# Which head copies GpSimd issues in a fused graph layer and attention kernel: keys instead of queries

## The chip, the cores and the metric

The kernel runs on one core of a Trainium2 chip. The metric is device time in microseconds (us) for one execution, from inputs in device memory to the output in device memory; the median of three runs stands for the kernel.

## The reference

Inputs are `x` (8 batches, 1024 rows, 256 features) and `adj` (1024 x 1024), all float32. A graph layer and an attention layer follow each other, each with a residual and a normalization of the rows:

```
x = layernorm(x + (adj @ x) @ W0 + b0)
q, k, v = x @ Wq + bq, x @ Wk + bk, x @ Wv + bv        # 8 heads of 32 features
scores = q @ k.T / sqrt(32) + (1 - adj) * -1e9
x = layernorm(x + softmax(scores) @ v @ Wo + bo)
```

## The kernel before

`layer_norm_1` computes the graph layer for all eight batches and stores its rows in DRAM. `layer_norm_2`, where the change lies, then takes one batch after another.

**Precision.** Products are made from values split in two parts, high and low. ScalarE writes the high part of the queries and keys of a head group (`qk_high`, L750), VectorE subtracts it from the exact value and writes the low part (`qk_low`, L842). There are two head groups of four heads, and eight such units a batch, counted by the semaphore `qk_lo_ready`: of the first group queries and keys of the first half of the rows, then of the second half. So the queries of the first group are complete at 3, its keys at 4. The first group's queries and keys are staged in one half of the tile `probsT`, which is why the trace names them `q_parts<-probsT` and `k_parts<-probsT`.

**Placing.** The staged layout has head `hh` in partitions 32 `hh` to 32 `hh` + 31. The scores want three parts of a head below one another (high, low, high of the queries against high, high, low of the keys), so that one matmul over 96 partitions sums all three products. `place_head(queue, g, hh, which)` (L619) issues three copies of 128 KB (32 partitions of 4 KB) for one head's queries (`which` 0) or keys (1). A batch has 48 such copies, 24 in each group. Each head has a semaphore for copies issued by SyncE (`parts_placed`) and one for copies issued by GpSimd (`placed_by_pool`); `wait_placed` waits for both, with the counts taken from the list `pool_copies`.

**Who issues.** SyncE's `place` goes over the heads, queries and then keys of each, and leaves out what `pool_copies` names. It waits for `qk_lo_ready` at head 0's queries and again at head 0's keys. GpSimd's `place` issues what `pool_copies` names. SyncE then has the batch's output store (L660, after GpSimd has normalized `h`, L730), the second group's 24 copies, the load of the next residual into `h` (L656) and of the next rows. GpSimd's `place` for the next batch stands at the end of its batch, ahead of the normalization.

**The order of a batch.** A batch has 64 steps (8 heads, 8 tiles of 128 query rows, the four heads of a group in turn). In step `i` TensorE makes the scores (L1042, two matmuls), VectorE adds the mask and takes the row minimum (L876), ScalarE takes the exponential (L798), TensorE transposes it (L1067), ScalarE and VectorE copy it out (L784, L791, L889), and TensorE multiplies by the values (L1088). Steps 0 to 3 are the first that need heads 0 to 3. Between the scores of steps 0 and 1, and after those of step 1, TensorE makes the last two units of the second group's queries and keys (L1002). At the end of a batch TensorE turns the next rows (L979), makes units 0 to 3 (L1002), the values (L1011) and units 4 and 5 (L1002) of the next batch. The first seven batches are a hardware loop on every engine (L1138 on TensorE, L962 on VectorE, L823 on ScalarE, L735 on GpSimd); the eighth stands behind it. Its front work (the units of batch 0) stands ahead of the loop.

Of the kernel before, what the change touches and what calls it, by code (L numbers as in the profile page):

```python
# [39 lines left out]
def build(nc, x, adj, weights, biases, out):  # L40
# [11 lines left out]
    with ExitStack() as whole:  # L52
# [3 lines left out]
        def sem(ctx, name):  # L56
# [24 lines left out]
        layer_norm_1(nc, sb, sem, x, adj, weights, biases, x1_dram, shared,  # L81
                     (B, N, D, NT, DC, HALVES, TPH, GROUPS, SCALE))
        layer_norm_2(nc, sb, sem, x1_dram, out, shared, (B, N, D, NT, DC, HALVES, TPH, HD, HG, GROUPS))


# [373 lines left out]
def layer_norm_2(nc, sb, sem, x1_dram, out, shared, sizes):  # L459
    B, N, D, NT, DC, HALVES, TPH, HD, HG, GROUPS = sizes  # L460
# [3 lines left out]
    QF = GROUPS * 2 * HALVES  # L464
# [16 lines left out]
    with ExitStack() as ctx:  # L481
# [34 lines left out]
        qk_lo_ready = sem(ctx, "qk_lo_ready")  # L516
# [26 lines left out]
        passed = sem(ctx, "passed2")  # L543
# [4 lines left out]
        def staged(g, which):  # L548

            if g == 0:  # L550
                return probsT[:, 1, 2 * which * N:2 * (which + 1) * N].rearrange("p (w n) -> p w n", w=2)
            return x1[:].rearrange("p (w t) d -> p w (t d)", w=2) if which else q1_staged[:]
# [41 lines left out]
        def outputT(g, t):  # L594

            if t == NT - 1:
                return o_last_hi[:, g], o_last_lo[:, g]
            return fT_hi[:, g, t * P:(t + 1) * P], fT_lo[:, g, t * P:(t + 1) * P]
# [8 lines left out]
        late_low = {0: (QF - 3,), 1: (QF - 2, QF - 1)}  # L607


        pool_copies = [(1, 0), (2, 0), (3, 0)]  # L610

        def wait_placed(engine, head, batches):

# [5 lines left out]
        def place_head(queue, g, hh, which):  # L619

            parts, order = ((q_parts, (0, 1, 0)), (k_parts, (0, 0, 1)))[which]
            for r, part in enumerate(order):
                queue.dma_start(parts[r * HD:(r + 1) * HD, HG * g + hh, :].bitcast(F32),  # L623
                                staged(g, which)[hh * HD:(hh + 1) * HD, part, :]) \
                     .then_inc((placed_by_pool if g == 0 and (hh, which) in pool_copies else parts_placed)
                               [HG * g + hh], 16)
# [3 lines left out]
        def at(b, per, n):  # L630

            assert n > 0
            return b * per + n
# [3 lines left out]
        @block.sync  # L637
        def _(sp):
            def place(b, g):

                for hh in range(HG):
                    for which in range(2):
                        if hh == 0:

                            sp.wait_ge(qk_lo_ready, at(b, QF, 4 * g + 3 + which))
                        if g or (hh, which) not in pool_copies:
                            place_head(sp, g, hh, which)

            def load_x1(b):

                for head in range(HG, HEADS):
                    wait_placed(sp, head, b)
                sp.dma_start(x1[:], rows(x1_dram, b)).then_inc(x1_loaded, 16)

            def residual(b):
                sp.dma_start(h[:], rows(x1_dram, b)).then_inc(res_loaded, 16)  # L656

            def result(b):
                sp.wait_ge(normed, b + 1)
                sp.dma_start(rows(out, b), h[:]).then_inc(stored, 16)  # L660

            def batch(b, last):

                place(b + 1, 0)
                result(b)
                place(b + 1, 1)
                sp.wait_ge(stored, 16 * b + 16)
                residual(b + 1)
                if not last:
                    load_x1(b + 2)  # L670

            sp.wait_ge(x1_stored, 16 * B)
            residual(0)
            place(0, 0)
            place(0, 1)
            load_x1(1)
            with sp.Fori(0, B - 2) as b:
                batch(b, False)
            batch(B - 2, True)
            sp.wait_ge(normed, B)  # L680
            sp.dma_start(rows(out, B - 1)[:, 0:POOL_SHARE], h[:, 0:POOL_SHARE]).then_inc(stored, 16)
            sp.wait_ge(normed_by_dve, 1)
            sp.dma_start(rows(out, B - 1)[:, POOL_SHARE:NT], h[:, POOL_SHARE:NT]).then_inc(stored, 16)
            sp.wait_ge(stored, 16 * (B + 1))

        @block.gpsimd
        def _(pool):
            pool.memset(ones[:], 1.0).then_inc(ones_ready, 1)
            pool.wait_ge(ones_ready, 1)

            def place(b):

                for which in range(2):
                    pool.wait_ge(qk_lo_ready, at(b, QF, 3 + which))
                    pool.sem_inc(passed, 1)
                    for hh in range(HG):
                        if (hh, which) in pool_copies:
                            place_head(pool, 0, hh, which)

            def batch(b, last):  # L700
                def widen(s):
                    pool.wait_ge(recip_ready, at(b, SETS, s + 1))
                    if s >= 1:
                        pool.wait_ge(recip_turned, at(b, SETS, s))
                    pool.tensor_tensor(recip_wide[:], recip[:, s, :].rearrange("p (h a) -> p h a", a=1)  # L705
                                       .broadcast_to([P, HG, HD]),
                                       ones[:].rearrange("p (a d) -> p a d", a=1).broadcast_to([P, HG, HD]),
                                       ALU.mult).then_inc(wide_ready, 1)

                def o_low(s):  # L710
                    high, low = outputT(s // NT, s % NT)
                    pool.wait_ge(o_ready, at(b, SETS, s + 1))
                    pool.tensor_tensor(low, o_full[:], high.bitcast(F32), ALU.subtract) \  # L713
                        .then_inc(o_lo_ready, 1)

                for s in range(SETS + 1):
                    if s < SETS:
                        widen(s)
                    if s >= 1:
                        o_low(s - 1)  # L720
                    if s == 2:
                        pool.wait_ge(res_loaded, 16 * b + 16)
                        pool.tensor_tensor(h[:], h[:], b_rows[:, 1:2, :].broadcast_to([P, NT, D]), ALU.add) \
                            .then_inc(res_ready, 1)
                if not last:
                    place(b + 1)
                pool.wait_ge(shift_ready, b + 1)
                pool.sem_inc(passed, 1)
                for t in range(POOL_SHARE if last else NT):
                    ins = pool.tensor_scalar(h[:, t, :], h[:, t, :], rstd[:, t:t + 1], shift[:, t:t + 1],  # L730
                                             ALU.mult, ALU.add)
                ins.then_inc(normed, 1)

            place(0)
            with pool.Fori(0, B - 1) as b:  # L735
                batch(b, False)
            batch(B - 1, True)
# [426 lines left out]
```

## Time and profile before

| | us |
|---|---|
| median of 3 runs | 1556.25 |
| lowest and highest | 1555.77, 1556.92 |
| profiled execution, own time | 1554.06 |
| its span, first to last instruction | 1551.9 |
| TensorE (PE) busy | 1467.3 (95%) |
| VectorE (DVE) busy | 1161.2 (75%) |
| ScalarE (ACT) busy | 1097.1 (71%) |
| GpSimd (POOL) busy | 296.8 (19%) |

The span is taken from one profiled execution; what lies between the span and its own time is outside the instructions. TensorE's granted clock is 0.980 of full speed in the mean. Rows are read with times from the span's start. PE is a matmul on TensorE, PEld the loading of its weights, SP is SyncE; a "q" behind an engine's name marks its sequencer.

### The profile page before, as it was taken

Reading aid. Unit: us, or ns where it says so; the run is one execution under the profiler, and the core shown is the slowest. Engines: PE = TensorE matmul, PEld = TensorE weight load, DVE = VectorE, ACT = ScalarE, POOL = GpSimd, SP = SyncE. Lnnn points to the kernel's source line nnn. Section 1 sums busy time; section 2 is a strip of 40 time slices with the busy share of each in tenths; the row PEclk is TensorE's granted clock in tenths of the full one; section 3 lists DMA queues with packets and bytes.
Section 4 is the critical chain, followed back from the end, with each engine's and each line's share of the span. In section 5 each row is a group of like instructions: output and inputs, shape, how many; then the busy total and the mean of one; then the engine's idle time right before and its main releaser. Section 6 shows DMA issues by size and latency. Waiting matters only on the chain.

```text
span 1551.9 us, 43322 instructions
## 1 busy us (share of the span) xinstructions
PE 1467.3 (95%) x15936; PEld 1230.9 (79%) x15936; DVE 1161.2 (75%) x2420; ACT 1097.1 (71%) x2008; POOL 296.8 (19%) x429
## 2 busy tenths in 40 slices
PE   7999997899989998999899989998999899998996
PEld 6888886688868887888688878887788778887885
DVE  5544344788768886888688858885888688878886
ACT  4221211798769876998599859985998589868995
POOL 6222421010122112211221122102111211122111
PEclk9999998999999999999999999999999999999998
DMA  6113123600081007200630054003500270017000
GB/s 207 55 54 108 55 81 115 157 2 3 2 206 42 2 2 176 72 2 3 150 97 3 2 124 124 2 3 91 156 3 2 64 184 2 2 34 185 2 2 28
DMA packets 64710, 101.08 MB, mean 65 GB/s; under 512 B 7536, under 2 KB 50160, under 8 KB 64496
## 3 DMA queue, kind: packets, MB, share of 16 engines
q1 hardware_dynamic: 61040, 88.76, 21.4%
q0 software_dynamic: 3456, 9.44, 2.8%
q8 instruction: 137, 2.24, 0.6%
q14 instruction: 77, 0.63, 0.1%
HBM read 31.07 MB, written 16.78 MB: 31 GB/s over the span
## 4 chain that ended last, share of the span: by engine, by line
PE 70%; DMA 4%; issue 3%; DVE 3%; SPq 2%; ACT 2%; DVEq 0%; ACTq 0%; POOL 0%
PE psum L1067 26%; PE psum L1042 18%; PE psum L1088 17%; PE psum L1002 4%; DMA k_parts<-probsT 4%; PE psum L1011 3%; SPq L623 2%; DVE psum L876 1%; PE psum L979 1%; PE psum L1074 1%; DVE probsT L889 1%; DVE probsT L842 0%; ACT probsT L750 0%; ACT x L750 0%; ACT probs L798 0%
## 5 line engine op out<-in xcount | busy, mean ns | idle before, releaser
L876 DVE CUSTOM_DVE_ANT_0 psum<-psum,mask 128x1024 f32<-128x1024 f32 x512 | 628.7, 1228 | 168.0 <-PE psum L1042 154.5
L798 ACT ACTIVATE probs<-psum,far 128x1024 f32<-128x1024 f32 x512 | 573.7, 1120 | 72.9 <-DVE far L876 66.0
L1067 PE MATMUL psum<-ident,probs 128*128 128x128 f32 x4096 | 534.0, 273 | 0.5
L1067 PEld LDWEIGHTS psum<-ident,probs 128*128 128x128 f32 x4096 | 472.9, 140 | 69.9 <-ACT probsT L784 11.6
L1042 PE MATMUL psum<-k_parts,q_parts 96*128 96x512 f32 x1024 | 370.6, 443 | 47.1 <-DMA k_parts<-probsT 36.6
L784 ACT ACTIVATE probsT<-psum 128x512 f32<-128x512 f32 x512 | 304.8, 595 | 24.2 <-PE psum L1067 22.9
L1088 PE MATMUL psum<-probsT,v 128*32 128x128 f32 x8192 | 276.7, 276 | 2.4 <-ACT probsT L791 2.4
L889 DVE COPY probsT<-psum 128x512 f32<-128x512 f32 x384 | 260.2, 678 | 0.0
L1088 PEld LDWEIGHTS psum<-probsT,v 128*32 128x32 f32 x8192 | 208.0, 109 | 45.4 <-issue 39.8
L1042 PEld LDWEIGHTS psum<-k_parts,q_parts 96*128 96x128 f32 x1024 | 157.6, 192 | 108.8 <-issue 81.5
L705 POOL TENSOR_TENSOR recip_wide<-recip,ones 128x128 f32<-128x128 f32 x128 | 51.3, 401 | 719.5 <-DVE recip L894 719.5
L410 PE MATMUL psum<-adjT_hi,x_hi 128*128 128x512 f32 x256 | 100.7, 393 | 5.4 <-POOL x_lo L206 5.4
L798 ACT ACTIVATION_READ_ACCUMULATOR probs<-psum,far 128x1 f32 x512 | 103.3, 202 | 0.0
L297 DVE TENSOR_TENSOR fT_lo<-psum,fT_hi 128x512 fp32r<-128x512 f32 x32 | 22.1, 691 | 108.0 <-ACT fT_hi L244 108.0
L244 ACT ACTIVATE fT_hi<-psum 128x512 fp32r<-128x512 f32 x32 | 19.1, 598 | 117.5 <-PE psum L410 117.5
L410 PE MATMUL psum<-adjT_hi,x_lo 128*128 128x512 f32 x256 | 99.9, 390 | 0.0
L410 PE MATMUL psum<-adjT_lo,x_hi 128*128 128x512 f32 x256 | 99.7, 389 | 0.0
L713 POOL TENSOR_TENSOR fT_lo<-o_full,fT_hi 128x128 fp32r<-128x128 f32 x112 | 51.3, 458 | 241.0 <-DVE fT_hi L903 241.0
L791 ACT ACTIVATE probsT<-psum 128x512 f32<-128x512 f32 x128 | 76.3, 596 | 0.0
L876 DVE DVE_READ_ACCUMULATOR2_ANT far<- 128x1 f32 x512 | 72.6, 142 | 0.0
L1011 PE MATMUL psum<-w_hi,fT_hi 128*128 128x256 f32 x240 | 72.1, 300 | 0.0
L1011 PE MATMUL psum<-w_hi,fT_lo 128*128 128x256 f32 x240 | 67.0, 279 | 0.0
(90 smaller groups left out, 1615.2 us busy)
## 6 DMA issues: line engine op xcount, KB each, us to landing
k_parts<-probsT SPq DMA_DIRECT2D x96, 128.0 KB, 4.1
q_parts<-q_staged SPq DMA_DIRECT2D x96, 128.0 KB, 2.5
k_parts<-x SPq DMA_DIRECT2D x96, 128.0 KB, 2.5
q_parts<-probsT POOLq DMA_DIRECT2D x72, 128.0 KB, 5.4
xin<-in_x SPq DMA_DIRECT2D x8, 1024.0 KB, 6.6
x_rows<-h SPq DMA_DIRECT2D x8, 1024.0 KB, 8.8
x<-x_rows SPq DMA_DIRECT2D x8, 1024.0 KB, 8.3
h<-x_rows SPq DMA_DIRECT2D x8, 1024.0 KB, 5.6
```

Source lines behind the costliest of these rows:

```text
L410: ins = pe.matmul(psum[:, c, :], lhsT, rhs, start=(mt == 0 and n == 0), stop=(mt == NT - 1 and n == 2))
L705: pool.tensor_tensor(recip_wide[:], recip[:, s, :].rearrange("p (h a) -> p h a", a=1) .broadcast_to([P, HG, HD]), ones[:].rearrange("p (a ...
L784: act.activation(probsT_of(s)[:, hh, 0:TPH, :].rearrange("p k q -> p (k q)"), psum[:, ring_bank("even", i), :], ACT.Copy).then_inc(act_tak ...
L791: act.activation(probsT_of(s)[:, hh, TPH:NT, :].rearrange("p k q -> p (k q)"), psum[:, ring_bank("odd", i), :], ACT.Copy).then_inc(act_tak ...
L798: act.activation(probs[:, i % 2], slot(i), ACT.Exp, bias=far[:, i:i + 1], scale=-1.0, accum_out=sums[:, i // HG, i % HG:i % HG + 1]).then_ ...
L876: dve.tensor_tensor_reduce(slot(i), slot(i), mask[:, i // HG % NT, :], 1.0, FAR, ALU.add, ALU.min, far[:, i:i + 1]).then_inc(masked, 1)
L889: dve.tensor_copy(probsT_of(s)[:, hh, TPH:NT, :].rearrange("p k q -> p (k q)"), psum[:, ring_bank("odd", i), :]).then_inc(dve_taken, 1)
L1002: ins = pe.matmul(psum[:, qk_banks[f], :], lhsT, rhs, start=(dc == 0 and n == 0), stop=(dc == DC - 1 and n == 2))
L1011: ins = pe.matmul(psum[:, bank, slot_cols], lhsT, rhs, start=(dc == 0 and n == 0), stop=(dc == DC - 1 and n == 2))
L1042: ins = pe.matmul(psum[:, 2 * (i % 2) + half, :], q_parts[0:PARTS * HD, head, qt * P:(qt + 1) * P], k_parts[0:PARTS * HD, head, half * BAN ...
L1067: ins = pe.transpose(psum[:, ring_bank(kind, i), t * P:(t + 1) * P], probs[:, i % 2, kt * P:(kt + 1) * P], ident[:])
L1088: ins = pe.matmul(psum[hh * HD:(hh + 1) * HD, O_BANK, 0:P], v[:, kt, head * HD:(head + 1) * HD], probsT_of(s)[:, hh, kt, :], start=(kt == ...
```

## The change

GpSimd copies the keys of heads 1 to 3 of the first group, and SyncE their queries; before, it was the other way round. GpSimd's `place` now waits for `qk_lo_ready` at 4 of the batch, and once only.

```diff
-        pool_copies = [(1, 0), (2, 0), (3, 0)]
+        pool_copies = [(1, 1), (2, 1), (3, 1)]
...
             def place(b):
 
-                for which in range(2):
-                    pool.wait_ge(qk_lo_ready, at(b, QF, 3 + which))
-                    pool.sem_inc(passed, 1)
-                    for hh in range(HG):
-                        if (hh, which) in pool_copies:
-                            place_head(pool, 0, hh, which)
+                pool.wait_ge(qk_lo_ready, at(b, QF, 4))
+                pool.sem_inc(passed, 1)
+                for hh, which in pool_copies:
+                    place_head(pool, 0, hh, which)
```

SyncE's queue becomes: queries of head 0 (from count 3), keys of head 0 (from count 4), queries of heads 1, 2 and 3. GpSimd's becomes: keys of heads 1, 2 and 3 (from count 4).

## Rows read from the trace of the kernel before

**Rows 1.** The page: the chain by line, and a DMA issue (KB, median us to landing).
```profile
PE psum L1067 26%; PE psum L1042 18%; PE psum L1088 17%; PE psum L1002 4%; DMA k_parts<-probsT 4%; PE psum L1011 3%; SPq L623 2%; DVE psum L876 1%; PE psum L979 1%; PE psum L1074 1%; DVE probsT L889 1%; DVE probsT L842 0%; ACT probsT L750 0%; ACT x L750 0%; ACT probs L798 0%
...
q_parts<-q_staged SPq DMA_DIRECT2D x96, 128.0 KB, 2.5
```

**Rows 2.** Waits of the whole span: us in total, times, longest us.
```profile
PE psum L1042 <- DMA k_parts<-probsT: 36.6, 8, 5.2
```

**Rows 3.** Timeline, 586 to 602 us, VectorE, SyncE, GpSimd: start, us, what.
```profile
586.22 0.75 DVE L842 SCALAR_TENSOR_TENSOR probsT<-psum,b_cols,probsT 128x512 fp32r<-128x512 f32 x1
...
587.68 0.75 DVE L842 SCALAR_TENSOR_TENSOR probsT<-psum,b_cols,probsT 128x512 fp32r<-128x512 f32 x1 [0.16 <-ACT probsT L750]
...
587.00 1.79 SPq L623 DMA_DIRECT2D q_parts<-probsT  x3
588.90 12.79 SPq L623 DMA_DIRECT2D k_parts<-probsT  x12
601.89 0.43 SPq L660 DMA_DIRECT2D out<-h  x1
...
587.57 4.43 POOL L623 DMA_DIRECT2D q_parts<-probsT  x9 [6.80 <-DVE probsT L842]
592.04 4.33 POOL L730 TENSOR_SCALAR h<-h,rstd,shift 128x256 f32<-128x256 f32 x8
```

**Rows 4.** Timeline of the same batch's first scores and first mask addition.
```profile
599.46 1.22 PE L1042 MATMUL psum<-k_parts,q_parts 96*128 96x512 f32 x2 [4.33 <-DMA k_parts<-probsT]
...
600.87 1.23 DVE L876 CUSTOM_DVE_ANT_0 psum<-psum,mask 128x1024 f32<-128x1024 f32 x1 [5.61 <-PE psum L1042]
```

**Rows 5.** Sequencers at the jump: xcount, ns min/median/max, first and last start; first scores.
```profile
L1138 PEldq COMPARE_BRANCH  x1: 6852/6852/6852, 591.7 to 591.7; - x1
L1138 PEldq FUSED_REGOPS  x1: 50/50/50, 598.6 to 598.6; - x1
...
L962 DVEq MOVE  x1: 36/36/36, 599.3 to 599.3; - x1
...
L1138 PEldq COMPARE_BRANCH  x7: 83/7490/8255, 430.5 to 1394.2; - x7
...
L1138 PEldq FUSED_REGOPS  x1: 55/55/55, 438.8 to 438.8; - x1
439.02 1.22 PE L1042 MATMUL psum<-k_parts,q_parts 96*128 96x512 f32 x2 [5.00 <-DMA k_parts<-probsT]
...
L1138 PEldq FUSED_REGOPS  x1: 50/50/50, 1241.3 to 1241.3; - x1
1241.98 0.79 PE L1042 MATMUL psum<-k_parts,q_parts 96*128 96x512 f32 x1 [4.80 <-DMA k_parts<-probsT]
```

**Rows 6.** One issue by itself and its landing; the third key copy in the chain.
```profile
L623 SPq DMA_DIRECT2D k_parts<-probsT x1: 1536/1536/1536, 588.9 to 588.9; - x1
DMA to landing us min/median/max: 6.7/6.7/6.7
...
591.84 7.50 DMA k_parts<-probsT
```

**Rows 7.** Timeline, 264 to 278 us, the first batch.
```profile
264.79 4.56 POOL L623 DMA_DIRECT2D q_parts<-probsT  x9 [10.93 <-DVE probsT L842]
...
264.76 0.75 DVE L842 SCALAR_TENSOR_TENSOR probsT<-psum,b_cols,probsT 128x512 fp32r<-128x512 f32 x1 [0.62 <-ACT probsT L750]
...
277.01 1.22 PE L1042 MATMUL psum<-k_parts,q_parts 96*128 96x512 f32 x2 [4.58 <-DMA k_parts<-probsT]
```

**Rows 8.** Timeline of the last batch's second pair of scores (weight load).
```profile
1402.90 0.30 PEld L1042 LDWEIGHTS psum<-k_parts,q_parts 96*128 96x128 f32 x2 [0.24 <-DMA k_parts<-probsT]
```

**Rows 9.** Windows: us, busy time (and instructions) by engine, granted clock, DMA share, GB/s.
```profile
600.00:602.00 2.00, 2.00 (x6) 1.56 (x5) 1.13 (x1) 1.13 (x1) 0.00 (x0) 0.50 0.81 189
```

## The prediction

> **What bounds the kernel now.** I read the page first: TensorE is the busiest engine and fills most of the chain that ended last, yet 4% of that chain is the DMA entry `k_parts<-probsT`, the placing of keys of the first head group [rows 1]. The list of waits gives its size: TensorE stands 36.6 us, 8 times, once for each batch, before the first scores (L1042) [rows 2]. So the change works at eight boundaries, and I read one, the batch that starts near 599 us, in the timeline.
>
> There VectorE finishes the low half of the queries at 586.97 (586.22 + 0.75) and of the keys at 588.43. SyncE issues head 0's three query copies from 587.00 and from 588.90 twelve key copies (heads 0 to 3). GpSimd starts its nine query copies at 587.57, 0.60 after the queries are done, at 0.49 each, and then normalizes `h` [rows 3]. TensorE has nothing left at 595.13 and begins the scores at 599.46, 4.33 later, when head 0's third key copy lands (591.84 + 7.50 = 599.34) [rows 4, 6].
>
> The wait's label hides a second cause. The sequencer rows show TensorE's jump back to the head of the batch loop (L1138): the branch takes 6.85 us here and 7.5 in the median, and the next instruction stands at 598.6, only 0.9 before the scores. At the first such boundary it is 438.8 against 439.02, at the last 1241.3 against 1241.98. There are six of these; the least of the seven branches, 0.083 us, is the one that ends the loop and isn't taken [rows 5]. So at six of eight boundaries even keys that landed at once would let TensorE start only 0 to 0.8 us sooner (I allow 0.2 from jump to scores, the smallest distance seen). The six sum to 2.5 us. Only the first batch (before the loop) and the last (the branch falls through) have no jump under the wait.
>
> **The change, part by part.** Nothing is added or removed: 24 copies of 128 KB for each batch, nine of them on GpSimd and fifteen on SyncE, before and after. Four things move.
>
> *GpSimd waits for the keys instead of the queries.* It starts at 588.43 + 0.60 = 589.03, 1.46 later. Behind its nine copies on the engine stands only the normalization of `h`, which moves from 592.04 to about 593.5 and ends at 597.8 in place of 596.4. Its only reader is the store that SyncE issues at 601.89, behind its own copies [rows 3]: cost nothing, with 4 us of cover; were the cover gone, 1.46 at most.
>
> *SyncE's queue.* After head 0's keys it holds queries of heads 1 to 3 in place of keys: nine copies for nine, of the same size. No saving, no cost.
>
> *Head 0's keys.* They no longer meet GpSimd's copies from the start. Two bounds for the landing of the third key copy: copies that meet no others land 2.5 after issue in the median [rows 1], so 588.90 + 2 x 0.60 + 2.5 = 592.6; or they follow GpSimd's stream as today, 599.34 + 1.46 = 600.8. Between them I go by the row nearest in kind: today SyncE's fourth copy, issued at 588.90, 1.33 after GpSimd's first, lands after 6.7, at 595.6, which is 8.0 after GpSimd's first [rows 3, 6]. After the change the third key copy is issued at about 590.1, 1.07 after GpSimd's first. So 589.03 + 8.0 = 597.0, an estimate, 2.3 sooner than now.
>
> *Heads 1 to 3.* Two queues must still move 24 copies; only the order changes. At the last boundary the second pair of scores already waits 0.24 for its copies [rows 8], so I expect head 1 to be complete when it is now, within half a microsecond.
>
> The sum, by boundaries:
> - First batch, no jump: GpSimd starts at 264.76 + 0.75 + 0.65 = 266.16 in place of 264.79, head 0 is complete at 266.16 + 8.0 = 274.2, and the scores of 277.01 begin at 274.3 [rows 7]. That is 2.7; head 1's unchanged landing takes some of it back, a faster clock after a shorter idle time could add. I take 2.5 (bounds 0 and 3.2).
> - Six boundaries with the jump: the keys (597.0) are in before the jump ends (598.6), so the gain is the distance to the jump, 2.5 for the six. TensorE works there at a granted clock of 0.50, its 1.2 GHz level, after the idle time [rows 9], and a start that much sooner does more of its work at that level; I take 2.0 (bounds 0 and 2.5 with an unchanged jump).
> - Last batch: between 0 and 2.5, near 0 because the second pair waits for copies as well: 0.3.
>
> Together 4.8 us. The profiled execution took 1554.06, the span plus 2.2 around it, and lies 2.2 under the median of the runs, so 1549.3 on its scale and 1551.5 on the median's. After a boundary the batch is held by TensorE, so I let a gain there reach the end undiminished; SyncE's second group of copies and the load of `h` behind it follow the scores and move along.
>
> **Why the jump may move.** Loading the loop's head again is itself a transfer, and it runs while the 24 copies are under way. The Trainium skill (Runtime: NRT & Kernel Launch, Instruction fetch mechanics) says that a taken branch outside the loaded window must fetch its target by DMA first. The trace agrees: 6.85 us taken against 0.083 not taken [rows 5]. The skill's DMA: Bandwidth & Descriptors (Queues, rings and completion order) has each DMA engine go round robin over the queues; by that a fetch would not stand behind the whole of GpSimd's queue, and the sum would stay at 4.8. Against it, the row of the third key copy shows 7.5 us for what takes 2.5 elsewhere [rows 1, 6].
>
> **Rivals.**
> - *The fetch comes later (slower).* If TensorE's fetch is held until GpSimd's stream has drained, the jump ends 1.46 later at six boundaries: 8.8 less the 2.5 of slack is 6.3 lost, less 2.8 gained in the first and last batch, 3.5 slower: 1559.7. It decides from a delay of 0.9 ((2.5 + 2.8) / 6). For it: the jump varies from 6.85 to 8.3 under the same code, so the copies reach it. Against: the copies are as many, and start as before on SyncE. Chance 0.17.
> - *Head 0's keys land behind GpSimd's last copy again (slower).* Then all eight boundaries lose 1.46: 11.7, 1568.0. Against: the key copies are issued 1.3 to 4.3 us after GpSimd's start today and level with it or 1.1 later then. Chance 0.08.
> - *The change gives nothing:* keys land no sooner, or what head 0 gains head 1 gives back: 1556. Chance 0.12.
> - *The jump gets shorter,* because fewer of GpSimd's copies are queued when TensorE jumps. VectorE's own jump ends at 599.3 and its first mask addition starts at 600.87 [rows 4, 5], so no more than about 1.5 for each boundary: 9 + 2.8 is 11.8 faster, 1544.4. Chance 0.12.
> - *The whole wait goes,* 36.6: 1519.7. The jump speaks against it. Chance 0.03.
>
> **How the numbers follow.** The forecast has the remaining 0.48; its own range is 1547.5 to 1554. About 0.2% (3.1 us) is what a measurement can tell from no change. Three quarters of the forecast lie beyond that (0.36), with the two faster rivals 0.51. Slower: 0.10 of the late fetch and 0.07 of the late keys, 0.17. The rest, 0.32, is no change. The range from 1544 to 1561 holds the forecast, no gain, nearly all of the late fetch and half of the shorter jump, 0.82.
>
> **What would show it.** GpSimd's copies start 0.6 after the keys' low half; SyncE's third key copy lands 5 to 7 us after its issue; in the first batch TensorE's wait falls from 4.58 to about 2; at the six jumps the wait falls by less than 0.8 and the sequencer's next instruction stands right before the scores; the 36.6 become about 31. Wrong if the branches at L1138's place get longer or shorter by a microsecond on average, if head 1's scores start to wait, or if the first batch keeps its 4.58.

## The result, and the profile after

The changed kernel takes 1539.17 us in the median (1538.16 to 1540.55), the kernel before beside it 1556.01: a ratio of 0.9894, 95% interval [0.9882, 0.9907]. The direction was forecast, the size was not: 16.8 us against 4.8, and the time lies below the range. The profiled executions, one of each kernel, took 1554.06 and 1539.64; their spans, 1551.9 and 1537.5, differ by 14.4, and that is the amount to be found in the rows. In the changed kernel's file every line behind the edit has a number lower by two (L1042 is now L1040, L1138 is L1136).

The page of the kernel after, two lines of its chain, answers to [rows 1]:

```profile
PE 72%; issue 5%; DVE 2%; ACT 2%; SPq 1%; DMA 1%; DVEq 0%; ACTq 0%; POOL 0%
PE psum L1065 26%; PE psum L1040 18%; PE psum L1086 17%; PE psum L1009 4%; PE psum L1000 4%; SPq L623 1%; PE psum L977 1%; DVE psum L874 1%; PE psum L1072 1%; DMA q_parts<-probsT 1%; DVE probsT L887 1%; ACT probs L796 1%; DMA k_parts<-probsT 0%; ACT probsT L789 0%; DVE far L874 0%
```

The placing of keys has gone from 4% of the chain to 0%. The list of waits (us in total, times, longest) says what stands before the scores instead, and answers to [rows 2]:

```profile
PE psum L1040 <- issue: 16.3, 6, 3.2
...
PE psum L1040 <- DMA q_parts<-probsT: 6.3, 5, 3.3
...
PE psum L1040 <- DMA k_parts<-probsT: 1.9, 1, 1.9
```

The 36.6 us are now 24.5 over these three lines, 18.2 of them (16.3 + 1.9) before the first scores; the prediction had about 31 there. The six jumps have lost the label of a DMA and carry "issue", time in which the engine waits for nothing that the profile shows: the data are there, and TensorE itself isn't ready. A new line has come: five of the second scores wait for the queries of head 1.

The batch of [rows 3, 4] in the timeline of the kernel after (start, us, what):

```profile
582.98 0.75 DVE L840 SCALAR_TENSOR_TENSOR probsT<-psum,b_cols,probsT 128x512 fp32r<-128x512 f32 x1 [0.16 <-ACT probsT L748]
...
582.30 1.79 SPq L623 DMA_DIRECT2D q_parts<-probsT  x3
584.21 1.90 SPq L623 DMA_DIRECT2D k_parts<-probsT  x3
586.14 11.11 SPq L623 DMA_DIRECT2D q_parts<-probsT  x9
597.45 0.43 SPq L660 DMA_DIRECT2D out<-h  x1
...
584.34 4.42 POOL L623 DMA_DIRECT2D k_parts<-probsT  x9 [8.26 <-DVE probsT L840]
588.79 4.30 POOL L728 TENSOR_SCALAR h<-h,rstd,shift 128x256 f32<-128x256 f32 x8
...
592.99 0.72 PE L1040 MATMUL psum<-k_parts,q_parts 96*128 96x512 f32 x2 [2.56 <-issue]
...
595.70 1.22 PE L1040 MATMUL psum<-k_parts,q_parts 96*128 96x512 f32 x2
...
595.84 1.23 DVE L874 CUSTOM_DVE_ANT_0 psum<-psum,mask 128x1024 f32<-128x1024 f32 x1 [5.28 <-issue]
...
600.13 1.22 DVE L874 CUSTOM_DVE_ANT_0 psum<-psum,mask 128x1024 f32<-128x1024 f32 x1
```

I count from SyncE's first query copy (587.00 before, 582.30 after). GpSimd starts at 2.04 in place of 0.57, 0.61 after the keys' low half (582.98 + 0.75), as forecast. The first scores start at 10.69 in place of 12.46. The sequencer rows of the same jump, and of all seven branches, answer to [rows 5] (times of a branch: min/median/max ns):

```profile
L1136 PEldq COMPARE_BRANCH  x1: 5772/5772/5772, 587.0 to 587.0; - x1
L1136 PEldq FUSED_REGOPS  x1: 50/50/50, 592.8 to 592.8; - x1
...
L960 DVEq MOVE  x1: 36/36/36, 595.5 to 595.5; - x1
...
L1136 PEldq COMPARE_BRANCH  x7: 83/5830/6435, 428.6 to 1378.9; - x7
```

TensorE's branch has become shorter, 7.49 to 5.83 us in the median, and the first scores still start 0.2 after it. The third key copy of head 0 answers to [rows 6] (the issue, its landing in us):

```profile
L623 SPq DMA_DIRECT2D k_parts<-probsT x1: 697/697/697, 585.4 to 585.4; - x1
...
DMA to landing us min/median/max: 5.2/5.2/5.2
```

It lands at 590.6, which is 8.3 after the first query copy; I had estimated 10.0, and before it was 12.34. Over the six boundaries with the jump it lands at 8.2 to 8.8, and before at 12.3 to 13.2.

The first batch (no jump) and the second pair of scores of the last batch answer to [rows 7, 8], from the timeline:

```profile
275.25 0.73 PE L1040 MATMUL psum<-k_parts,q_parts 96*128 96x512 f32 x2 [1.87 <-DMA k_parts<-probsT]
...
1387.97 0.73 PE L1040 MATMUL psum<-k_parts,q_parts 96*128 96x512 f32 x2 [3.33 <-DMA q_parts<-probsT]
```

**Where the 14.4 us are.** From the third mask addition on the batch runs alike, so its time, counted from SyncE's first query copy of the batch, gives each boundary's gain. First batch: 21.17 to 18.22, 2.95 gained. Six boundaries with the jump: 2.91, 2.23, 2.58, 1.77, 1.80 and 2.08, together 13.4. Last batch: 0.72 lost, since its second scores now wait 3.33 for head 1's queries. The sum is 15.6; the first batch began 1.16 later in the execution after, ahead of anything that the change touches, which leaves 14.4. The third mask additions of the batch read and of the first batch, from the timelines (before, before, after; that of the batch read after stands above at 600.13):

```profile
607.05 1.22 DVE L876 CUSTOM_DVE_ANT_0 psum<-psum,mask 128x1024 f32<-128x1024 f32 x1
...
285.34 1.22 DVE L876 CUSTOM_DVE_ANT_0 psum<-psum,mask 128x1024 f32<-128x1024 f32 x1
...
283.55 1.22 DVE L874 CUSTOM_DVE_ANT_0 psum<-psum,mask 128x1024 f32<-128x1024 f32 x1
```

### The profile page after: what moved, and what is told of

It reads as the page before. It is cut to its first block, busy times and chain, and to the rows that moved or that the text cites. A ratio compares the mean times of both kernels' runs of the same rounds, so it can differ in the third digit from the quotient of the medians.

```text
span 1537.5 us, 43307 instructions
## 1 busy us (share of the span) xinstructions
PE 1465.2 (95%) x15936; PEld 1227.1 (80%) x15936; DVE 1160.6 (75%) x2420; ACT 1096.5 (71%) x2008; POOL 295.9 (19%) x429
## 4 chain that ended last, share of the span: by engine, by line
PE 72%; issue 5%; DVE 2%; ACT 2%; SPq 1%; DMA 1%; DVEq 0%; ACTq 0%; POOL 0%
PE psum L1065 26%; PE psum L1040 18%; PE psum L1086 17%; PE psum L1009 4%; PE psum L1000 4%; SPq L623 1%; PE psum L977 1%; DVE psum L874 1%; PE psum L1072 1%; DMA q_parts<-probsT 1%; DVE probsT L887 1%; ACT probs L796 1%; DMA k_parts<-probsT 0%; ACT probsT L789 0%; DVE far L874 0%
## 5 line engine op out<-in xcount | busy, mean ns | idle before, releaser
L1040 PE MATMUL psum<-k_parts,q_parts 96*128 96x512 f32 x1024 | 369.2, 442 | 35.4 <-issue 16.3
L1040 PEld LDWEIGHTS psum<-k_parts,q_parts 96*128 96x128 f32 x1024 | 155.4, 191 | 100.3 <-issue 72.0
```

The lines of the kernel that those rows point to most:

```text
L1040: ins = pe.matmul(psum[:, 2 * (i % 2) + half, :], q_parts[0:PARTS * HD, head, qt * P:(qt + 1) * P], k_parts[0:PARTS * HD, head, half * BAN ...
```

## The experiments

Times are medians, ratios are to the kernel before. Each edit is to the kernel named, "before" or "after"; a "branch" is that of TensorE, in the median of its seven, and a time "at" some number of us is counted from the batch's first query copy. A theory of the shorter branch came first: GpSimd's copies that stand in the DMA queues ahead of TensorE's fetch hold it up, and the change leaves fewer of them issued when TensorE jumps. It jumps 4.1 us after GpSimd's first copy before (591.7 against 587.57) and 2.7 after (587.0 against 584.34).

**1. Queries, but started late** (after). Is it the start or the operand?

```diff
-        pool_copies = [(1, 1), (2, 1), (3, 1)]
+        pool_copies = [(1, 0), (2, 0), (3, 0)]
```

> GpSimd keeps the queries of heads 1 to 3, as in the kernel before, but starts them only when the keys are ready, as in the kernel after. Theory of the start: what gained the 16 us is only that GpSimd's nine copies start about 1.5 us later, so that head 0's copies and TensorE's jump find less in front of them; then this kernel is as fast as the one after, 1536 to 1543 us, and TensorE's branch takes about 5.8 us in the median. Rival, the operand: it counts that SyncE has queries and GpSimd keys; then the time stays at 1550 to 1556 us.

1539.66, 0.9914 [0.989, 0.9937], the time of the change, with a branch of 5.73 us. So which of the two GpSimd copies makes no difference; that it waits for the keys does.

**2. SyncE alone** (after). GpSimd copies nothing.

```diff
-        pool_copies = [(1, 1), (2, 1), (3, 1)]
+        pool_copies = []
```

> SyncE issues all 24 copies of the first group, GpSimd none. Theory of the stream: GpSimd's copies stand in the way of the heads that are wanted first; without them head 1 is complete about 9.5 us after the first query copy is issued (13.3 in the kernel after), the copies land in the order of the heads, TensorE's branch gets shorter than 5.8 us, and the time is 1526 to 1536 us. Rival, the second queue is needed: 24 issues of 0.6 us on one queue bring head 3 later than now, steps 2 and 3 wait for it, and the time is 1540 to 1550 us.

1548.05, 0.9959 [0.9943, 0.9974]. The branch falls to 3.39 and the first scores come at about 8.3, but the fourth scores wait for head 3 (first query copy at 581.77). The timeline:

```profile
601.00 1.22 PE L1040 MATMUL psum<-k_parts,q_parts 96*128 96x512 f32 x2 [2.48 <-DMA k_parts<-probsT]
```

The theory is right on the branch, the rival on the time: with one queue the last head comes too late. SyncE issues its last copy of the group 16.5 us after the first here, and 13.9 in the kernel after.

**3 and 4. TensorE's jump taken out** (3: of before, 4: of after). The batch loop of TensorE alone is written out; the other engines keep theirs.

```diff
-            with pe.Fori(0, B - 1) as b:
+            for b in range(B - 1):
```

> The kernel before with TensorE's batch loop written out. Theory that its first scores waited for two things of the same length, the jump and head 0's third key copy: without the jump they start right at that landing, 0 to 1 us sooner at six boundaries, 1549 to 1555 us. Rival, the jump alone: a gain of 2 us and more at each, 1537 to 1544 us.

1547.82, 0.9965 [0.995, 0.998], between the two expectations. The chain and the timeline of this kernel at the batch whose first query copy is issued at 584.18:

```profile
588.94 6.45 DMA k_parts<-probsT
...
595.43 1.22 PE L1042 MATMUL psum<-k_parts,q_parts 96*128 96x512 f32 x2 [2.91 <-DMA k_parts<-probsT]
```

The scores start when the third key copy lands (588.94 + 6.45 = 595.39), at 11.2. The landing has come 0.6 to 1.9 sooner over the six boundaries: TensorE's fetch had held head 0's keys as the copies held the fetch. In the kernel before, the third key copy lands behind the fourth at all six (12.34 and 11.75 in the batch read); without TensorE's jump it does so at one.

> The kernel after with TensorE's batch loop written out, so that TensorE doesn't jump; VectorE and ScalarE still do. Theory that the jumps still bound the kernel after, TensorE's first: the first scores come up to 2.4 us sooner at six boundaries, and up to 10 us are gained, 1529 to 1535 us. Theory that head 1's copies bind there: first scores sooner, second scores unmoved, 1536 to 1540 us.

1538.57, 0.9897 [0.9876, 0.9917]: nothing beyond the change. The timeline (first query copy at 582.40):

```profile
591.11 0.73 PE L1040 MATMUL psum<-k_parts,q_parts 96*128 96x512 f32 x2 [0.58 <-DMA k_parts<-probsT]
...
595.53 0.73 PE L1040 MATMUL psum<-k_parts,q_parts 96*128 96x512 f32 x2 [2.31 <-DMA q_parts<-probsT]
...
595.83 1.23 DVE L874 CUSTOM_DVE_ANT_0 psum<-psum,mask 128x1024 f32<-128x1024 f32 x1 [5.16 <-issue]
```

The first scores are 2 us sooner (8.7), and the second hardly move (13.1, 13.4 with the jump): they wait for head 1's queries. VectorE's first mask addition waits for its own jump, as in the kernel after.

**5. No jumps after** (after). The loops of TensorE, VectorE and ScalarE are written out, each as in 3.

```diff
-            with dve.Fori(0, B - 1) as b:
+            for b in range(B - 1):
```

> The kernel after with the batch loops of TensorE, VectorE and ScalarE written out. Theory that the jumps bound it: 1525 to 1533 us. Theory that head 1's copies bind: the second scores still start right when head 1's last copy lands, 13 to 13.6 us after the first query copy is issued, as at the last boundary of the kernel after, which has no jump; 1535 to 1540 us.

1527.74, 0.9824 [0.9801, 0.9846]. First scores at 8.2, second at 12.7, still for head 1's queries, as its timeline shows (first query copy at 581.10):

```profile
593.79 0.73 PE L1040 MATMUL psum<-k_parts,q_parts 96*128 96x512 f32 x2 [2.41 <-DMA q_parts<-probsT]
```

With 4 this says that in the changed kernel TensorE's jump costs nothing as long as VectorE and ScalarE jump as well: 11 us go only when theirs go too.

**6 and 7. GpSimd normalizes first** (after). Its copies come some 8 us after SyncE's first. In 7 they are, besides, of the last heads (the keys of head 2 and both of head 3).

```diff
-                if not last:
-                    place(b + 1)
...
                 ins.then_inc(normed, 1)
+                if not last:
+                    place(b + 1)
```

> The kernel after, but in the loop GpSimd normalizes h first and then copies the keys of heads 1 to 3, so that its copies start about 8 us after the first query copy in place of 2. Theory of the depth (TensorE's fetch takes the longer, the more of GpSimd's copies stand queued when it jumps): the branch takes 3.5 to 4.2 us as with SyncE alone, the first scores start near 8.5 us, the second near 11.5, and the time is 1520 to 1533 us. Rival: any copies that keep the DMA engines busy hold the fetch alike, so the branch stays at 5.5 to 6 us; or the keys of heads 2 and 3 now come too late and what the first scores gain is lost there; 1536 to 1548 us.

1551.13, 0.9983 [0.9971, 0.9996]. The branch falls to 3.95, right for the theory of the copies in front; but the time lies above both expectations. Head 1 now comes late, and in the batch read the second scores wait as long as the first did before. The timeline (first query copy at 582.13):

```profile
597.67 1.22 PE L1040 MATMUL psum<-k_parts,q_parts 96*128 96x512 f32 x2 [4.38 <-DMA k_parts<-probsT]
```

```diff
-        pool_copies = [(1, 1), (2, 1), (3, 1)]
+        pool_copies = [(2, 1), (3, 0), (3, 1)]
```

> As the one that normalizes first, but GpSimd has the keys of head 2 and both of head 3, and SyncE all of heads 0 and 1 and the queries of head 2. Theory of the depth and of the order of the heads: head 1 is complete at 10 to 11 us, head 3 at 16 to 17, and the time is 1518 to 1530 us, at or below the one that normalizes first. Rival: heads 2 and 3 come too late and hold steps 2 and 3; 1534 to 1545 us.

1555.69, 1.0014 [1.0, 1.0028], again above both expectations: the branch is 3.97, and in the batch that starts at 586.41 the wait has gone on to the third scores, 3.15 there. Nine copies that start at 8 us come too late for the heads that they serve, 1 to 3 in run 6, 2 and 3 in run 7; a late start is no gain by itself.

**8 and 9. Fewer copies, as early as before** (before). GpSimd copies the queries of head 3 alone, then of heads 2 and 3, from the queries' completion.

```diff
-        pool_copies = [(1, 0), (2, 0), (3, 0)]
+        pool_copies = [(3, 0)]
```

> The kernel before, but GpSimd copies only the queries of head 3, three copies in place of nine, with its start as early as before; SyncE has the other 21. Theory of the depth: GpSimd's three copies have drained before TensorE's fetch, and the branch takes 3.5 to 4.5 us in the median in place of 7.5. Rival, that GpSimd's early start delays the fetch whatever its number: 6.5 us and more. The time isn't what is asked, since one queue with 21 copies brings head 3 later; about 1538 to 1550 us.

1525.20, 0.9812 [0.9788, 0.9837], better than the change and than the expected 1538 to 1550. The branch is 4.91, above the expected 3.5 to 4.5. The timeline (first query copy at 578.95):

```profile
579.52 1.54 POOL L623 DMA_DIRECT2D q_parts<-probsT  x3 [6.79 <-DVE probsT L842]
...
588.83 0.72 PE L1042 MATMUL psum<-k_parts,q_parts 96*128 96x512 f32 x2 [1.75 <-issue]
590.76 0.62 PE L1042 MATMUL psum<-k_parts,q_parts 96*128 96x512 f32 x2
```

First scores at 9.9 and second at 11.8, with no wait between: head 1 is in at 11.2.

```diff
-        pool_copies = [(1, 0), (2, 0), (3, 0)]
+        pool_copies = [(2, 0), (3, 0)]
```

> The kernel before with the queries of heads 2 and 3 on GpSimd, six copies, started as early as before. Theory of the depth: the branch takes between the 4.9 us of three copies and the 7.5 of nine, 5.7 to 6.7 us in the median; the time lies between 1525 and 1554, at 1530 to 1543 us. Rival, that three copies happen to miss the fetch and any more hold it fully: 7 us and more, 1548 to 1556 us.

1538.94, 0.9892 [0.9876, 0.9909], branch 6.28: between, as a price for each copy wants it.

**10. Three copies and no jumps** (the kernel of 8). The loops of TensorE, VectorE and ScalarE are written out as in 5.

```diff
-            with act.Fori(0, B - 1) as b:
+            for b in range(B - 1):
```

> The kernel with three copies on GpSimd, started early, and the batch loops of TensorE, VectorE and ScalarE written out. What the jumps still cost there: the first mask addition could start some 2 us sooner, but the second scores wait for head 1 (11 us), so 1 to 2 us for each of six boundaries: 1513 to 1521 us. Rival, the copies alone bind: 1522 to 1526 us.

1512.25, 0.9722 [0.9706, 0.9739]: 2.8% under the kernel before, the fastest here, and just below the expected range.

**11. Three copies, late** (after).

```diff
-        pool_copies = [(1, 1), (2, 1), (3, 1)]
+        pool_copies = [(3, 1)]
```

> The kernel after with only the keys of head 3 on GpSimd, three copies, started when the keys are ready. If, as the theory of the depth has it, the number of GpSimd's copies in front counts and its start only through that number, this is within 5 us of the kernel with three copies early: branch 4.2 to 5.2 us, 1521 to 1531 us. Rival, an early start is worth something by itself because the engines carry fewer copies later: 1532 to 1540 us.

1526.75, 0.9814 [0.9798, 0.983], branch 4.99. With so few, whether they start early (8) or late makes no difference: the number of copies in front counts.

The sequencers' rows of TensorE's seven branches (median in the middle) in run 2, without copies of GpSimd's:

```profile
L1136 PEldq COMPARE_BRANCH  x7: 83/3390/3956, 426.8 to 1386.1; - x7
```

In run 6, with nine that come after the jump has begun:

```profile
L1136 PEldq COMPARE_BRANCH  x7: 83/3950/4296, 426.9 to 1388.7; - x7
```

In run 8, with three in front:

```profile
L1138 PEldq COMPARE_BRANCH  x7: 83/4910/5156, 425.8 to 1369.6; - x7
```

In run 11, with three:

```profile
L1136 PEldq COMPARE_BRANCH  x7: 83/4990/5176, 425.4 to 1369.6; - x7
```

In run 9, with six:

```profile
L1138 PEldq COMPARE_BRANCH  x7: 83/6276/6392, 428.9 to 1380.8; - x7
```

With nine in front it was 7.49 [rows 5], so the median grows with each copy in front. A copy taken from GpSimd goes to SyncE in these runs, so the count is one of GpSimd's copies and not of all.

The trace holds the fetch itself. Its DMA packets have a kind "instruction", and inside each of the six taken branches of before, after and runs 1, 2, 6 to 9 and 11 lies just one of them on queue 8, of 16 KB; I take it for TensorE's fetch. The DMA view of before in the batch read, first from the jump (591.65) to 595.60, then of the next 0.1 us (packets, MB, share of 16 engines; q0 is GpSimd's queue, which run 2 lacks, q1 SyncE's):

```profile
q0 software_dynamic: 273, 0.77, 82.2%
q1 hardware_dynamic: 75, 0.20, 19.3%
...
q8 instruction: 1, 0.02, 84.1%
```

So the fetch starts 4.0 us after the jump (84.1% of 16 engines over 0.1 us make 1.35 us for the packet), and the branch ends 1.5 behind it. In the mean of six boundaries the wait for that start is 4.8 us before, 3.3 after, 1.2 without GpSimd's copies (run 2), 2.1 and 2.2 with three (8, 11) and 3.5 with six (9); the packet takes 1.0 to 1.4, and 1.3 to 1.5 follow it, everywhere. So 1.5 of the 1.65 us that the change took off the branch in the mean are this wait.

**12. No jumps before** (before). The three loops written out as in 5 and 10, GpSimd's nine copies as they were. If the shorter jump were all of the change's gain, this kernel would have it too.

```diff
-            with pe.Fori(0, B - 1) as b:
+            for b in range(B - 1):
```

> The kernel before with the batch loops of TensorE, VectorE and ScalarE written out, to see what the change is worth without any jump. Theory of the jump: most of the change's 16 us came from TensorE's shorter jump, so without jumps the kernel before lies near the one after without jumps (1527.7): 1526 to 1533 us. Rival, the keys: head 0 still lands 3 us later than after the change and the batch waits for it, 1536 to 1545 us.

1542.70, 0.9924 [0.9908, 0.9941]. That theory fell and the rival held: the first scores wait for head 0's keys, which come at 11.3. The timeline (first query copy at 582.20):

```profile
593.48 0.73 PE L1042 MATMUL psum<-k_parts,q_parts 96*128 96x512 f32 x2 [2.94 <-DMA k_parts<-probsT]
```

With 5 this makes a square: with the jumps the change takes 16.8 us off (1556.01 to 1539.17), without any of them 15.0 (1542.70 to 1527.74). So the earlier landing of the copies is enough by itself where nothing jumps; where TensorE jumps, the first scores still stand 0.2 us behind the jump, so they came sooner because the jump ended sooner too.

## Why the size was wrong, step by step

- *What bounds the kernel.* Right: two things ended within a microsecond of each other at six boundaries, head 0's keys and TensorE's jump. Run 3 shows that with TensorE's jump taken out the wait for the keys is left, and run 12 that it is left with all jumps out.
- *GpSimd's start, and the normalization behind it.* Right: 0.61 after the keys' low half; `h` is done at 593.1 (588.79 + 4.30) and its store goes at 597.45, 4.4 of cover.
- *Head 0's keys.* The direction was right, the size not everywhere: estimated 10.0 after the first query copy, measured 8.3 in the batch read, so at the six boundaries only the jump was left; in the first batch, 9.8 against 10.0, the estimate held and the wait fell from 4.58 to 1.87, the "about 2" of the prediction.
- *The step that failed:* "six boundaries with the jump ... the gain is the distance to the jump, 2.5 for the six", taken as 2.0. Its premise, an unchanged jump, is false: the sign that the prediction had named, branches shorter by a microsecond, came. Nine copies cost the branch 7.49 - 3.39 = 4.1 us, 0.46 each; the change has six of them issued at the jump (2.7 us after the first, at 0.49 each) in place of all nine (4.1 us after), which by that price is 1.4, and the branch is 1.66 shorter. The copies in front hold up head 0's keys and TensorE's fetch alike, so what moved one moved the other, and the distance between them set no bound. I had priced as two causes what was one. The six gave 13.4 of the 15.6.
- *The rival that came closest,* the shorter jump at 0.12, named the cause but was capped at 1.5 a boundary by VectorE's first mask addition. That cap is wrong too. In the batch read VectorE's jump ended later than before (13.2 in place of 12.3), and over the six the first mask addition gained only 0.6 in the mean, yet the six gained 2.2 each. Before, the batch was held by the second scores (16.0) and the second mask addition behind them, which had waited 1.52 for TensorE. The timeline of before:

```profile
603.03 1.05 PE L1042 MATMUL psum<-k_parts,q_parts 96*128 96x512 f32 x2
...
604.29 1.23 DVE L876 CUSTOM_DVE_ANT_0 psum<-psum,mask 128x1024 f32<-128x1024 f32 x1 [1.52 <-PE psum L1042]
```

  And that of after:

```profile
597.66 1.22 DVE L874 CUSTOM_DVE_ANT_0 psum<-psum,mask 128x1024 f32<-128x1024 f32 x1
```

  The second mask addition went from 17.3 to 15.4, right behind the first. The cap looked at the first consumer behind the jump, and the gain was at the next one.
- *The clock.* I had allowed for a loss by a start at the lower level, and it went the other way. In the window in which the first scores now run, TensorE has its full clock, against 0.50 in [rows 9]; it falls in the next window, in the projections between the first and the second scores (the windows of the kernel after; columns as in [rows 9], the granted clock third from the end):

```profile
592.00:594.00 2.00, 1.01 (x4) 0.86 (x5) 0.00 (x0) 0.00 (x0) 1.09 (x3) 1.00 1.03 266
594.00:596.00 2.00, 2.00 (x6) 1.14 (x5) 0.16 (x1) 0.32 (x1) 0.00 (x0) 0.56 0.67 174
```

  Before, all six boundaries with a jump show a fall to 0.50; after, three of them show none. The mean over the span went from 0.980 to 0.989. Over these six TensorE works for 25.4 us at the lower level before, and for 10.2 after. If work at half the clock lasts twice as long, half of the difference, 7.6, is the most that the clock can have given, an estimate; the rest of the 13.4, 5.8 at least, isn't the clock's. A finer division was not measured.
- *Last batch.* Expected +0.3, measured -0.7: head 1 did give something back there, the new wait for its queries that the prediction put under "wrong if head 1's scores start to wait". The clock falls there after the change (1389.6 to 1393.0), and before it didn't.
- *The rule of round robin.* The prediction set the Trainium skill (DMA: Bandwidth & Descriptors, Queues, rings and completion order), by which each DMA engine goes round robin over its queues, against the row of the key copy. The trace gives each its due. The DMA view of before from 597.8 to 598.1, and that of run 8 from 0.7 us after its jump (583.60) to 2.1, where its fetch starts:

```profile
q0 software_dynamic: 1, 0.00, 0.2%
...
q1 hardware_dynamic: 119, 0.32, 102.3%
```

  The fetch doesn't stand behind the whole of GpSimd's queue: in the batch read it starts at 595.6, and GpSimd's last packet ends at 598.0. But it isn't let through at once either: 4.0 us pass, against 1.0 at the same boundary of run 2. Nor is GpSimd's queue all that it waits for: in run 8 nothing of it is left by then, and SyncE's queue alone fills the engines. So the 0.46 us for each GpSimd copy is a price for all the work that is waiting; in which order a DMA engine takes it stays open.

## What to carry to other kernels

When two waits end within a microsecond of each other at one place, ask whether one cause stands behind both before the second is taken as a floor for the first: here copies in the DMA queues delayed the data and the code alike. A loop's jump can hold a transfer (here 16 KB) and belongs in the account of what runs beside it; the way to test it is to write the loop out on one engine, then on all. And a cap worked out from the next consumer holds only if the batch is held by that consumer: follow the wait two steps further (here to the second mask addition).

## What was not expected of the hardware

- A taken branch of TensorE costs 3.4 us with none of GpSimd's copies about and 7.5 with nine of 128 KB in front, about 0.46 for each. SyncE's copies of head 0, under way at the jump too, are in the 3.4.
- It works the other way too: without TensorE's jump the third key copy landed 0.6 to 1.9 us sooner (run 3).
- More copies on the second queue are not better: none 1548, three 1525, six 1539, nine 1556 (early) or 1539 (late).
- With the three loops written out, another 13 us go (1525.20 to 1512.25).
